# A wide one-hot comparison in two halves a step earlier, and GpSimd's gather indices brought by SyncE's DMA

**Profiler page.** One profiled execution on the slowest core, in us unless ns is written; L12 is line 12 of the kernel. 1 busy time (PEld: TensorE's weight loads), 2 busy tenths in 40 slices (PEclk: granted clock), 3 DMA queues, 4 the chain that ended last, 5 costly groups with the idle time before them and its releaser, 6 DMA issues.

```text
span 2022.7 us, 64940 instructions
## 1 busy us (share of the span) xinstructions
PE 1551.9 (77%) x22236; PEld 1208.7 (60%) x22237; DVE 1340.0 (66%) x2301; ACT 395.0 (20%) x1188; POOL 880.2 (44%) x851
## 2 busy tenths in 40 slices
PE   3566669768778788878707777279999999999866
PEld 1344433346566666666606666268888888888723
DVE  8666665376777777778896777746666666666612
ACT  0255520000000011111203111012222222222200
POOL 1000000068888888888400000157777777666200
PEclk8555579888898898999959999689999999999878
DMA  1000034144444454555303333183333333333300
GB/s 31 6 0 0 0 128 165 50 99 95 98 100 100 99 106 103 103 103 106 70 0 85 99 101 83 36 315 90 89 88 85 88 85 83 84 82 81 125 21 11
DMA packets 243945, 166.43 MB, mean 82 GB/s; under 512 B 154036, under 2 KB 229321, under 8 KB 241868
## 3 DMA queue, kind: packets, MB, share of 16 engines
q10 hardware_dynamic: 161856, 62.57, 13.7%
q1 hardware_dynamic: 57483, 65.68, 9.7%
q0 software_dynamic: 24576, 37.80, 9.0%
HBM read 128.55 MB, written 36.99 MB: 82 GB/s over the span
## 4 chain that ended last, share of the span: by engine, by line
PE 39%; DVE 7%; issue 2%; DMA 2%; ACT 2%; POOL 1%; ACTq 0%; DVEq 0%; SPq 0%; POOLq 0%
PE ps L552 11%; PE ps L562 7%; PE ps L779 7%; PE ps L540 5%; PE ps L812 3%; PE ps L843 3%; DVE adj L1398 1%; DVE adj L1402 1%; PE ps L808 1%; PE ps L519 1%; ACT low L994 1%; POOL adj L479 1%; DMA low<-step_ids 1%; DMA adj<-xl_table,idx 1%; ACT low L1016 0%
## 5 line engine op out<-in xcount | busy, mean ns | idle before, releaser
L552 PE MATMUL ps<-low,adj 128*128 128x64 bf16 x13920 | 486.2, 197 | 89.9 <-DVE adj L1296 83.0
L552 PEld LDWEIGHTS ps<-low,adj 128*128 128x128 bf16 x13920 | 451.0, 101 | 135.4 <-DVE adj L1296 107.6
L479 POOL DMA_INDIRECT adj<-xl_table,idx x384 | 438.4, 1142 | 113.1 <-issue 89.0
L479 POOL DMA_INDIRECT adj<-a_table,idx x384 | 398.9, 1039 | 166.5 <-issue 94.8
L1296 DVE TENSOR_TENSOR adj<-low,adj 128x2048 bf16<-128x2048 f16 x291 | 355.3, 1221 | 1.9
L486 POOL COPY idx<-srcI 128x16 int32<-128x16 int32 x2 | 2.4, 1218 | 723.7 <-DMA xl_table<-adj 406.6
L1302 DVE TENSOR_TENSOR low<-col_f,dstL 128x512 f32<-128x512 f32 x288 | 197.5, 686 | 51.7 <-PE ps L779 45.7
L1498 DVE TENSOR_TENSOR low<-ps,adj 128x384 f32<-128x384 f32 x144 | 80.2, 557 | 200.3 <-PE ps L812 150.6
L779 PE MATMUL ps<-low 128*73 128x128 f32 x1152 | 145.8, 279 | 42.4 <-ACT low L994 42.0
L655 PE MATMUL ps<-low 128*128 128x128 bf16 x768 | 109.0, 295 | 81.0 <-issue 59.4
L562 PE MATMUL ps<-low 128*128 128x128 f32 x1152 | 163.6, 285 | 0.0
(11 more groups left out here) (319 smaller groups left out, 1815.3 us busy)
## 6 DMA issues: line engine op xcount, KB each, us to landing
low<-step_ids ACTq DMA_DIRECT2D x294, 160.0 KB
adjacency<-adj SPq DMA_DIRECT2D x8, 2048.0 KB, 7.5
adj<-adjacency SPq DMA_DIRECT2D x8, 2048.0 KB, 11.0
adj<-xl_rows SPq DMA_DIRECT2D x144, 96.0 KB, 2.0
xl_rows<-adj SPq DMA_DIRECT2D x128, 96.0 KB
adj<-xl_table,idx POOLq DMA_INDIRECT x384
adj<-a_table,idx POOLq DMA_INDIRECT x384
adj<-in_edge_attr_dram ACTq DMA_DIRECT2D x147, 32.0 KB
```

The lines of the kernel that those rows point to most:

```text
L479: pool.indirect_dma_start(dst(r, j), None, table[:, :], bass.IndirectOffsetOnAxis(idx[u][:, r * G + j:r * G + j + 1], 0)) \
L552: last = pe.matmul(kv[s % SLOTS][:, 0:C], ohS[s % SLOTS][:, b, :], table[:, part, b * C:(b + 1) * C], start=b == 0 and part == 0, stop=b = ...
```

**Timings so far.**

| what | value |
|---|---|
| time, median of 3 runs | 2021.82 us (2018.31 to 2023.88) |
| the profiled execution, its own time | 2024.54 us |
| its span | 2022.7 us |
| granted TensorE clock, mean | 0.872 |
| PE / PE weight load busy | 1551.9 us (77%) / 1208.7 us (60%) |
| DVE busy | 1340.0 us (66%) |
| POOL busy | 880.2 us (44%) |
| ACT busy | 395.0 us (20%) |
| gathers of layer 1 (L479) | 384, mean 1142 ns |
| gathers of layer 2 (L479) | 384, mean 1039 ns |
| wide comparison (L1296) | 291, mean 1221 ns |
| index copies (L468) | 64 to 66, median 492 ns, 202 to 1165 ns |

**Computes.**

```python
# layer 1: attention over edges
xl = x @ W_l.T + b_l ; xr = x @ W_r.T + b_r ; e = edge_attr @ W_e.T
m = leaky_relu(xl[src] + xr[dst] + e, 0.2)
logits = einsum('ehc,hc->eh', m, att)
alpha = segment_softmax(logits, dst)
out = segment_sum(alpha[:, :, None] * xl[src], dst) + bias
# layer 2: an MLP on the edges, mean over the target's edges
m = relu(concat([hid[src], hid[dst]]) @ W1 + b1) @ W2 + b2
out = segment_sum(m, dst) / max(count, 1)
```

**Modification.** The fourth tile's comparison is issued as two comparisons of 128x1024, with other VectorE work between them, and in layer 1 it is made for step q+2 instead of q+1. TensorE waits for each half before the matmuls that read it. GpSimd no longer copies the indices: SyncE issues a DMA from `srcI` into `idx[u]` when all four chunks of the batch that used it have arrived, for the batch after next; the first two batches of layer 1 are loaded before its first chunk, and those of layer 2 at the end of layer 1's chunks. GpSimd's waits on its own copies and on the landed rows before them go with the copies.

```diff
--- before.py
+++ after.py
@@ -127,7 +127,7 @@
         btab = sb("btab", [P, NT], I32)
         bpack = sb("bpack", [1, 2, NQ - GS + 1], I32)
         ctab = sb("ctab", [P, NT], I32)
-        srcI = sb("srcI", [P, (NCH + IXQ) * G], I32)
+        srcI = sb("srcI", [P, NCH * G], I32)
         qtab = sb("qtab", [1, NCH], I32)
         dstK = sb("dstK", [P, NT * G])
         dstL = sb("dstL", [P, NT * G])
@@ -358,14 +358,26 @@
 
             wait_next("steps_made")
 
+            def bring_rows_of(layer, u, batch):
+
+                load(idx[u][:, :], srcI[:, bass.ds(batch * IXQ * G, IXQ * G)], f"{layer}_idx{u}")
+
             def chunks(layer, body):
 
+                def turn(t, after=None):
+                    for u in range(2):
+                        for s in range(GS):
+                            body((2 * t + u) * GS + s, s, 2 * t + u)
+                        if after is None:
+                            bring_rows_of(layer, u, 2 * (t + 1) + u)
+                        elif after:
+                            bring_rows_of(after, u, u)
+
                 sp.sem_inc(S(f"{layer}_here"), NB)
-                for s in range(GS):
-                    body(s, s, 0)
-                with sp.Fori(1, NCH // GS) as i:
-                    for s in range(GS):
-                        body(i * GS + s, s, i)
+                turn(0)
+                with sp.Fori(1, NCH // (2 * GS) - 1) as t:
+                    turn(t)
+                turn(NCH // (2 * GS) - 1, {"l1": "l2"}.get(layer, ""))
                 sp.sem_inc(S(f"{layer}_here"), 1)
 
             def arrived(layer, s, i):
@@ -380,6 +392,8 @@
                 load(spill_dram[:, bass.ds(c, 1), :].rearrange("p o c -> p (o c)"), g64[s][:, 0:FAR * C],
                      f"l1_spill{s}")
 
+            for u in range(2):
+                bring_rows_of("l1", u, u)
             chunks("l1", keep)
             for s in range(GS):
                 sp.wait_ge(S(f"l1_spill{s}"), 16 * NCH // GS)
@@ -459,15 +473,7 @@
                             c = (2 * t + u) * IXQ + r
                             early = isinstance(c, int) and c < GS
                             if r == 0:
-                                pool.wait_ge(S(f"{layer}_idx"), 2 * t + u + 1)
-                            if r == IXQ - 1:
-
-                                if not early:
-                                    for z in range(GS):
-                                        pool.wait_ge(S(f"{layer}_rows{z}"), (2 * t + u) * (16 * tiles * IXQ // GS))
-                                pool.tensor_copy(idx[1 - u][:, :],
-                                                 srcI[:, bass.ds(((2 * t + u) + 1) * IXQ * G, IXQ * G)]) \
-                                    .then_inc(S(f"{layer}_idx"), 1)
+                                pool.wait_ge(S(f"{layer}_idx{u}"), 16 * t + 16)
                             if not early:
 
                                 begins = pool.value_load(qtab[0:1, bass.ds(c - GS + 1, 1)], min_val=1, max_val=NQ)
@@ -480,10 +486,6 @@
                                                         bass.IndirectOffsetOnAxis(
                                                             idx[u][:, r * G + j:r * G + j + 1], 0)) \
                                     .then_inc(S(f"{layer}_rows{r}"), 16)
-                if layer != "l1":
-                    last = f"l{int(layer[1]) - 1}"
-                    pool.wait_ge(S(f"{last}_idx"), NCH // IXQ + 1)
-                pool.tensor_copy(idx[0][:, :], srcI[:, 0:IXQ * G]).then_inc(S(f"{layer}_idx"), 1)
                 turn(0)
                 with pool.Fori(1, NCH // (2 * IXQ)) as t:
                     turn(t)
@@ -545,9 +547,10 @@
 
             def take_near(layer, q, s, table):
 
-                done(pe, f"{layer}_ohS", q)
                 done(pe, f"{layer}_near", q - SLOTS)
                 for b in range(NB):
+                    if b % (NB // 2) == 0:
+                        done(pe, f"{layer}_ohS", 2 * q + b // (NB // 2))
                     for part in range(3):
                         last = pe.matmul(kv[s % SLOTS][:, 0:C], ohS[s % SLOTS][:, b, :],
                                          table[:, part, b * C:(b + 1) * C], start=b == 0 and part == 0,
@@ -865,7 +868,7 @@
             def bring_ids(layer, q, s):
 
                 for name in {"l1": ("ohT", "ohS"), "l2": ("ohT", "ohS"), "l3": ("ohS",)}[layer]:
-                    done(act, f"{layer}_{name}", q - GS)
+                    done(act, f"{layer}_{name}", q - GS if name == "ohT" else 2 * (q - GS) + 1)
                 act.dma_start(idb[s % GS][:, :], ids_dram[bass.ds(q, 1), 0:P + EC].to_broadcast([P, P + EC])) \
                     .then_inc(S(f"{layer}_ids{s % GS}"), 16)
 
@@ -1165,13 +1168,12 @@
             link(v.tensor_scalar(qcol[0:NT - P, 1:2], qcol[0:NT - P, 3:4], float(P), None, ALU.mult))
             wait_next("ids_ps")
             for j in range(G):
-                v.tensor_copy(split(srcI[:, 0:NCH * G], G)[:, :, j], ps[:, 0, j * P:(j + 1) * P])
+                v.tensor_copy(split(srcI[:, :], G)[:, :, j], ps[:, 0, j * P:(j + 1) * P])
                 last = v.tensor_copy(split(dstK[:, :], G)[:, :, j],
                                      ps[:, 6, j * NT:(j + 1) * NT] if j < FAR else ps[:, 7, 0:NT])
             link(last)
             link(v.tensor_tensor(split(dstL[:, :], G), split(dstK[:, :], G),
                                  bqb[:, :, None].to_broadcast([P, NT, G]), ALU.subtract))
-            v.memset(srcI[:, NCH * G:(NCH + IXQ) * G], 0)
             v.tensor_copy(qtab[:, :], ps[0:1, 1, 0:NCH])
             v.tensor_single_scalar(pen[:, :], dstL[:, :], 0.0, op=ALU.is_ge)
             link(v.tensor_single_scalar(more_p, dstL[:, :], float(P), op=ALU.is_lt))
@@ -1288,13 +1290,15 @@
                 v.tensor_scalar(o, ids, part_f[:, 0:1], None, ALU.is_equal) \
                     .then_inc(S(f"{layer}_ohT"), 1)
 
-            def onehot_S(layer, q, s, i):
-
-                done(v, f"{layer}_near_ps", q - SLOTS)
+            def onehot_S(layer, q, s, i, half):
+
+                if half == 0:
+                    done(v, f"{layer}_near_ps", q - SLOTS)
                 v.wait_ge(S(f"{layer}_ids{s}"), i * 16 + 16)
                 ids = idb[s][:, 0:P].bitcast(F16)
-                v.tensor_tensor(ohS[s % SLOTS][:, :, :], ids[:, None, :].to_broadcast([P, NB, P]),
-                                node16[:, :, :], ALU.is_equal).then_inc(S(f"{layer}_ohS"), 1)
+                part = slice(half * NB // 2, (half + 1) * NB // 2)
+                v.tensor_tensor(ohS[s % SLOTS][:, part, :], ids[:, None, :].to_broadcast([P, NB // 2, P]),
+                                node16[:, part, :], ALU.is_equal).then_inc(S(f"{layer}_ohS"), 1)
 
             def onehot(layer, q, s):
 
@@ -1351,7 +1355,6 @@
                 v.reduce_sum(lg[:, bass.ds(q * G * H1, G * H1)], split(wgt[:, :], D1), AX.X).then_inc(S("l1_lg"), 1)
 
             def step1(q, s, i):
-                onehot_S("l1", q + 1, (s + 1) % GS, i + (s + 1) // GS)
                 unpack(v, back, q, s, 0, 0, row=1)
                 if not first(q):
                     logits(q - 1)
@@ -1363,16 +1366,20 @@
                 done(v, "l1_near", q)
                 v.tensor_tensor(prod[:, FAR * C:G * C], ga[s % SLOTS][:, FAR * C:G * C], near[s][:, :], ALU.add) \
                     .then_inc(S("l1_z"), 1)
+                onehot_S("l1", q + 2, (s + 2) % GS, i + (s + 2) // GS, 0)
                 onehot_T("l1", q + 1, (s + 1) % GS, i + (s + 1) // GS, ("l1_ga",), idb[(s + 1) % GS][:, P:P + EC])
                 done(v, "l1_z", q)
                 v.scalar_tensor_tensor(out=lky[:, :], in0=prod[:, 0:G * C], scalar=0.2, in1=prod[:, 0:G * C],
                                        op0=ALU.mult, op1=ALU.max).then_inc(S("l1_lky"), 1)
+                onehot_S("l1", q + 2, (s + 2) % GS, i + (s + 2) // GS, 1)
                 done(v, "l1_lky", q)
                 v.tensor_tensor(split(wgt[:, :], C), split(lky[:, :], C),
                                 vecs[:, VATT:VATT + 1, :].to_broadcast([P, G, C]), ALU.mult) \
                     .then_inc(S("l1_wgt"), 1)
             onehot_T("l1", 0, 0, 0, ("l1_ga",), idb[0][:, P:P + EC])
-            onehot_S("l1", 0, 0, 0)
+            for q in range(2):
+                for half in range(2):
+                    onehot_S("l1", q, q, 0, half)
             steps(v, step1)
             logits(NQ - 1)
             done(v, "l1_lg", NQ - 1)
@@ -1499,10 +1506,12 @@
                                 split(ring[:, bass.ds(c % GS * (G * HID), FAR * HID)], HID), ALU.add) \
                     .then_inc(S("l2_z"), 1)
                 onehot("l2", q, s)
+                onehot_S("l2", q + 2, (s + 2) % GS, i + (s + 2) // GS, 0)
                 onehot_T("l2", q + 2, (s + 2) % GS, i + (s + 2) // GS, ("l2_ga",), idb[(s + 2) % GS][:, P:P + EC])
-                onehot_S("l2", q + 2, (s + 2) % GS, i + (s + 2) // GS)
+                onehot_S("l2", q + 2, (s + 2) % GS, i + (s + 2) // GS, 1)
```

(3 more changed lines are left out.)

**Forecast.** GpSimd was taken to set the pace in layer 1 and TensorE to fill layer 2. Savings of 17 + 30 = 47 us on GpSimd's path, counted as about 38 us, gave 1984 us, range 1968 to 2008.

**After the run.** Run time went down by 1.7%.

The changed kernel takes 1987.9 us (median of 4 runs, 1984.58 to 1991.09) beside 2022.85 us of the kernel before: ratio 0.9826, 95% interval 0.9804 to 0.9848, 35 us less. On a second chip, where it was timed again, it took 1989.64 us beside 2018.73 us: 0.9844 (0.9826 to 0.9862), 29 us less.

A forecast was written before the change was run, and what follows sets the result against it.

The forecast's parts named there:

- 30 us for shorter gathers: Layer 1's 384 gathers: with the comparison in halves, a caught gather waits half as long, 30 us off GpSimd's path.
- 17 us for GpSimd's index copies: Layer 1: 32 copies of 675 ns, 22 us, move to a DMA; about 17 us net as part of the gap returns.
- a bound of 0.09 times 384: Layer 1: most that halving could save, 0.09 us for each of 384 gathers, about 36 us.
- The place of the comparison: TensorE gets its comparison a step earlier; no time was put on this.
- the sum of 47 us for GpSimd's path: Layer 1: 17 us from the copies plus 30 us from shorter gathers, off GpSimd's path.
- What was counted off the sum, 47 to 38: Layer 1: VectorE hardly idle near the end, and landings and spills ending more GpSimd waits, leave about 38 us.
- the 0.06 us that the prediction gave: VectorE pays one more instruction start a step, about 0.06 us, in idle time.
- The claim that nothing saved on GpSimd or VectorE can show in layer 2: Layer 2: TensorE is busy 97.47 us of 100, so savings on GpSimd or VectorE cannot show.
- The way to the other side: Late ids or indices and more VectorE instructions lengthen 144 steps by 0.1 us or more beyond savings: about 2035 us; slower 0.06.

**Why the prediction was right.**

It gave 1984 us, 1968 to 2008, and a chance of 0.87 for faster; 1987.9 us was measured, against 2022.85 us before. The direction and the main mechanism hold. That the total came out within 4 us is in part luck: it had priced two gains, 30 us for shorter gathers once the wide comparison is cut into halves, and 17 us for GpSimd's index copies, which a DMA of SyncE replaces. The halves did nearly all of both: alone they took 44.2 us off the time from the first to the last gather of that layer, where the whole change took 47.2, and on a second chip 24 us off the kernel, where the whole change took 29.

**The main cause: the comparison in halves holds GpSimd half as long at a time.** GpSimd paces layer 1 before and after: its 384 gathers (indirect DMAs that it issues), with some 0.30 us between two, fill nearly all of it. A gather that starts while VectorE compares is held until that instruction ends: in the kernel before 119 gathers started 0.07 to 1.12 us into a comparison, and every one of them ended 0.81 to 0.85 us after that comparison did, while the nine that started in its first 0.03 or last 0.02 us took 0.94 to 0.95 us, the time of an unheld gather (a tenth, at the very end, was caught by what came next). Halving the comparison took the gathers' mean from 1142 to 1062 ns. With the halves alone and the copies kept the kernel took 1982.71 us against 2028.51 us (0.977), and 0.9879 on another chip; with the comparison whole and all else changed it took 2018.61 us (0.9958) and the gathers 1163 ns. The table puts each of layer 1's gathers to the VectorE instruction that had last begun when it started. It gives how many fall to the comparison, and the time over 0.94 us of these and of all others, in sum:

| kernel | started in the comparison | their time over 0.94 us | the same of all others |
|---|---|---|---|
| before | 126 | 62.9 us | 14.6 us |
| indices by DMA alone | 135 | 72.9 us | 10.9 us |
| whole comparison, a step ahead, indices by DMA | 109 | 71.9 us | 13.6 us |
| halves alone | 83 | 26.1 us | 18.6 us |
| halves alone, second chip | 96 | 30.0 us | 24.7 us |
| halves back to back, old place, indices by DMA | 140 | 42.4 us | 9.8 us |
| changed kernel | 79 | 25.8 us | 21.1 us |
| changed kernel, second chip | 94 | 31.3 us | 29.3 us |

So a gather that the whole comparison catches loses 0.50 to 0.66 us, and one that a half catches 0.30 to 0.33 us. Part of the gain goes back: in the changed kernel the product of 128x256 right behind the second half, with two inputs in SBUF as well, catches 99 gathers with 15.3 us in sum, against 5 with 0.7 us before.

The prediction put 30 us on this, out of a bound of 0.09 times 384, which is 35 us and not the 36 it wrote; the gathers fell by 30.5 us in the changed kernel's profile (438.4 to 407.9). The Trainium skill, page "SBUF — State Buffer", section "Who interferes with whom", says that a VectorE instruction with two SBUF inputs contends with a GpSimd instruction that reads SBUF. The trace agrees: half a comparison (both inputs in SBUF) held a gather, which reads its index column from SBUF, to 1.39 us when it started 0.12 us into it, and the sum with one input did not hold one (0.94 us).

**The place of the comparison is worth nothing that the runs show.** The prediction noted that TensorE gets its comparison a step earlier and put no time on it. Rightly: TensorE's 73.3 us of waiting for it in layer 1 went to 0.6, but TensorE does not pace that layer; VectorE, which uses its result, waited 108.4 us for gathered rows. The comparison whole and a step ahead, with the indices by DMA, took 0.9958 of the time before; whole in its old place, with the indices by DMA, 0.9965; in halves in its old place, 0.9801.

**The copies were priced too high: 17 us, against 5 to 7.** This term of the sum was mis-sized. With the indices by DMA and nothing else changed the kernel took 2021.69 us against 2028.51 us, 7 us less (2 to 12 by the interval); beside the halves they were worth 5 us on another chip, and there the intervals just overlap. The prediction took the copies at their busy time, 675 ns each, and did not count that the comparison held them as it holds gathers. With halves and the copies kept, the 30 copies of layer 1's loop fell from 666 to 288 ns, 11.4 of their 20.0 us, and to 298 ns on the second chip. So the halves alone bring most of that gain, and the two gains overlap; the prediction added them as if apart. Besides, the gap in front of a gather is 0.30 us and only 0.16 us behind a copy, so 3.6 us came back as idle time. With the copies gone and the comparison whole, the gathers took 6.3 us more. That the hold of a removed copy passes to the next gather would explain this, but it is not shown: two profiles of one kernel differ by more (407.9 and 421.6 us). That the sum of 47 us for GpSimd's path met the 47.2 us by which first to last gather shrank is luck in part: the halves alone did 44.2 of it, 32.8 in the gathers and 11.4 in the copies.

**What was counted off the sum, 47 to 38, was right in size and only partly in kind.** The prediction took 9 us off because VectorE would be hardly idle near the end of layer 1, and landings and writes of rows would end more of GpSimd's waits. The second did not happen: the idle time between gathers stayed at 0.30 us each. The first did: at the end of the layer VectorE's last product starts 14.3 us behind the last gather and not 7.9. Its step is longer by more than the 0.06 us that the prediction gave: the two halves take 2 x 684 against 1222 ns, 0.15 us, and the sum now waits for the product ahead of it, 27.3 us in 144 steps, 0.19 us. Its steps come 3.35 to 3.46 us apart after the last gather. Two more losses lie behind layer 1 and were not foreseen. The second pass over layer 1's rows took 193.1 us against 187.6. It took 192.2 to 193.1 us in all five profiles of kernels with the indices by DMA, whole comparison or halves, and 187.6 to 188.7 us in all three of kernels with copies. So it goes with the DMA of the indices. From the 13th to about the 48th of its 144 steps it runs as in the kernel before, 15.7 us for twelve, and after that twelve take 16.1 to 16.4 us; by what way stays open. From the end of that pass to the copy of layer 2's target table it took 7.1 us more (47.9 against 40.8), since the projection there ran at the lower of TensorE's two clock levels (1.2 and 2.4 GHz). In the chain of waits of the changed kernel:

```profile
1254.72 14.26 PE ps L521 x64
```

In the kernel before the same 64 matmuls took 7.55 us. There the granted clock was 0.50 from 1263.9 us, and 1.00 again at 1291.2, just before they began at 1291.65. In the changed kernel it was 0.50 from 1225.5 to 1290.3 us, through all of them. In both TensorE did little while VectorE normalised (2.5 us of 27 before, 1264 to 1291 us; 5.1 us of 33 after, 1221 to 1254 us). The low level lasted through the projection in four of the five profiles of kernels with the indices by DMA (7.19 us for 32 matmuls, against 3.83), and not in the fifth, nor in the three of kernels with copies (3.83 to 4.22). What makes it likelier was not tried.

The claim that nothing saved on GpSimd or VectorE can show in layer 2, where TensorE is full, is borne out: from the copy of its target table to its last sum it took 603.9 us against 603.1.

**The way to the other side did not come about.** The prediction's strongest case against itself was that ids or indices arrive late and that each of the 144 steps grows. Late ids or indices would have shown as waits of VectorE or GpSimd in layer 1. After its first gather GpSimd waits for no index load there, and VectorE's idle time before the comparison is 0.0 us. VectorE's work per step did grow, by more than 0.1 us, but GpSimd sets the pace and the steps came 3.68 us apart on average, where it was 3.96. At the start of layer 2 VectorE waits 18.3 us for ids, but it waited 17.9 us for them before as well.

**What to carry to other kernels.**

When GpSimd's gathers pace a stage, look in the timeline for gathers that run long while a VectorE instruction with two SBUF inputs is running, and cut that instruction into shorter ones, even back to back: here one cut in two took 24 to 46 us off 2020. Don't price a small instruction that is itself being held at its busy time (here 0.67 us, and 0.29 us once the comparison was cut); two remedies for the same hold don't add. After a change that speeds the pacing engine, read the stages behind it too, for here some 12 us were given back in stages that the diff hardly touches (5.5 us in the second pass, 7.1 us at the projection).

**What the hardware showed that I had not expected.**

- GpSimd is let through between two VectorE instructions that follow each other at once: a gather caught by the first of two halves was released at about 608.54 us, 0.61 us before the pair ended, and 77 of 79 such gathers were.
- Only the start of a gather is exposed. In the kernel with the halves back to back one that began at 601.19 us took 0.96 us although the pair of halves began at 601.71. In the kernel before a comparison begins during 115 of layer 1's gathers, and none of them ends 0.8 us behind it.
- The same kernel, with the halves alone, had gathers of 1056 and 1083 ns on two chips and gained 46 and 24 us. The comparison caught 83 gathers in one profile and 96 in the other, with the same instructions; that this is how GpSimd's rhythm happens to fall against VectorE's is a reading and was not tried.
